# Linear attention on one core: another order of the same operations on four engines within each step

**Profile.** How to read it: one execution, slowest core, us unless ns; L and a number is a source line. 1 busy time by engine, 2 the same in 40 slices (tenths; PEclk the granted TensorE clock), 3 DMA queues, 4 the chain that set the end, 5 groups by cost and what they waited for, 6 DMA issues and landing times.

```text
span 1785.1 us, 65487 instructions
## 1 busy us (share of the span) xinstructions
PE 1571.5 (88%) x29500; PEld 1034.5 (58%) x29500; DVE 1172.0 (66%) x2212; ACT 748.2 (42%) x1390; POOL 445.1 (25%) x404
## 2 busy tenths in 40 slices
PE   7999959867899999899999999999998869988796
PEld 5666635534556665666666666566656644655553
DVE  5888744445877887786787788678768231444268
ACT  3344522253444445354444444434443131333357
POOL 4101000012522532451352344235234020100000
PEclk9899959967999999998999999899998679999899
DMA  3000001110000100000000000001000030000000
GB/s 93 1 2 1 1 18 31 60 56 3 24 12 4 32 12 24 12 12 24 13 12 24 13 12 32 4 12 33 12 4 12 3 90 24 1 1 1 1 1 25
DMA packets 24435, 33.62 MB, mean 19 GB/s; under 512 B 3955, under 2 KB 20323, under 8 KB 24163
## 3 DMA queue, kind: packets, MB, share of 16 engines
q1 hardware_dynamic: 24163, 29.49, 5.5%
HBM read 27.39 MB, written 1.05 MB: 16 GB/s over the span
## 4 chain that ended last, share of the span: by engine, by line
PE 66%; DVE 15%; POOL 8%; issue 7%; ACT 4%; DMA 0%; POOLq 0%; DVEq 0%; ACTq 0%; SPq 0%
PE ps L1205 10%; PE ps L1242 5%; POOL arena L1791 4%; PE ps L1229 4%; PE ps L1354 4%; PE ps L871 3%; PE ps L423 3%; PE ps L1374 3%; DVE arena L1858 3%; PE ps L435 2%; PE ps L1498 2%; DVE arena L1908 2%; PE ps L1283 2%; PE ps L1251 2%; PE ps L388 2%
## 5 line engine op out<-in xcount | busy, mean ns | idle before, releaser
L1858 DVE SCALAR_TENSOR_TENSOR arena<-arena,g_cw 128x512 f32<-128x512 f32 x336 | 328.7, 1017 | 15.5 <-ACT arena L1542 15.5
L1205 PE MATMUL ps<-x_T,g_kqv 128*128 128x512 f32 x448 | 244.6, 650 | 1.9 <-issue 1.3
L1541 ACT ACTIVATE arena<-ps 128x512 f32<-128x512 f32 x112 | 67.0, 598 | 242.6 <-PE ps L1205 239.4
L1242 PEld LDWEIGHTS ps<-arena 32*32 32x32 f32 x8192 | 83.9, 107 | 96.4 <-DVE arena L1918 52.5
L1229 PEld LDWEIGHTS ps<-arena 32*32 32x32 f32 x8192 | 82.3, 108 | 85.6 <-issue 40.7
L1242 PE MATMUL ps<-arena 32*32 32x16 f32 x8192 | 97.1, 182 | 39.1 <-issue 19.7
L1599 ACT ACTIVATE arena<-ps 128x384 f32<-128x384 f32 x80 | 37.6, 491 | 187.4 <-PE ps L1283 187.4
L1229 PE MATMUL ps<-arena 32*32 32x16 f32 x8192 | 93.4, 182 | 16.3 <-DVE arena L1913 7.3
L1354 PE MATMUL ps<-g_wg,x_T 128*128 128x384 f32 x256 | 102.3, 525 | 0.0
L681 DVE TENSOR_REDUCE arena<-ps 128x2 f32<-128x512 f32 x128 | 83.5, 682 | 25.2 <-PE ps L388 25.1
L1205 PEld LDWEIGHTS ps<-x_T,g_kqv 128*128 128x128 f32 x448 | 76.4, 197 | 40.2 <-issue 33.7
(11 more groups left out here) (342 smaller groups left out, 3310.8 us busy)
## 6 DMA issues: line engine op xcount, KB each, us to landing
g_kqv<-in_g_kqv SPq DMA_DIRECT2D x8, 896.0 KB, 4.6
g_wg<-in_g_wg SPq DMA_DIRECT2D x8, 384.0 KB, 3.0
g_wo<-in_g_wo SPq DMA_DIRECT2D x8, 384.0 KB, 3.0
m_wi<-in_m_wi SPq DMA_DIRECT2D x16, 128.0 KB, 2.2
arena<-in_f_w SPq DMA_DIRECT2D x2, 704.0 KB, 5.1
arena<-in_m_wgT SPq DMA_DIRECT2D x8, 176.0 KB
arena<-in_m_wuT SPq DMA_DIRECT2D x8, 176.0 KB
arena<-in_m_wdT SPq DMA_DIRECT2D x8, 176.0 KB
```

Source lines behind the costliest of these rows:

```text
L1205: ins = pe.matmul(p[:, :], g3_kqv[:, c, blk * P:(blk + 1) * P], h_T[:, c, i % 2 * 512:(i % 2 + 1) * 512] .rearrange("p (c b t) -> p b c t" ...
L1242: ins = pe.matmul(bank[1][r, u * 16:(u + 1) * 16], W_c[r, u, :], Yc[r, u, :], start=True, stop=True)
L1858: dve.scalar_tensor_tensor(y[:, m, :, :], x[:, m, :, tap:tap + S], g3_cw[:, i // 2, w + m, tap:tap + 1], y[:, m, :, :], ALU.mult, ALU.add) ...
```

**Timings so far.**

| | before |
|---|---|
| median of three runs | 1782.16 us |
| the profiled execution's own time | 1786.85 us |
| its span in the profile | 1785.1 us |
| TensorE matmul busy | 1571.5 us, 88% |
| VectorE busy | 1172.0 us, 66% |
| ScalarE busy | 748.2 us, 42% |
| GpSimd busy | 445.1 us, 25% |
| mean granted clock of TensorE | 0.933 of full speed |
| chain that ended last | TensorE 66%, VectorE 15%, GpSimd 8%, issue 7%, ScalarE 4% |

**Task.**

```python
def _L1_attn_ref(x, ...):                  # H, DK, DV = 32, 48, 96
...
    h = rmsnorm(x, rms1_w)
    q = short_conv(h @ Wq, conv_q_w).reshape(b, t, H, DK)     # four taps along time, then silu
    k = short_conv(h @ Wk, conv_k_w).reshape(b, t, H, DK)
    v = short_conv(h @ Wv, conv_v_w).reshape(b, t, H, DV)
    q, k = (l2norm(q), l2norm(k))
    g = -jnp.exp(A_log) * jax.nn.softplus(h @ Wa + dt_bias)
    beta = jax.nn.sigmoid(h @ Wb)
    o = gated_delta_rule(q, k, v, g, beta)
    gate = (h @ Wg).reshape(b, t, H, DV)
    o = rmsnorm(o, gnorm_w) * jax.nn.silu(gate)
    o = o.reshape(b, t, VD) @ Wo
    h2 = x + o
    ff = rmsnorm(h2, rms2_w)
    return h2 + jax.nn.silu(ff @ W1) * (ff @ W3) @ W2

    def step(S, inp):                      # in gated_delta_rule, scanned over time
        qt, kt, vt, gt, bt = inp
        S = S * jnp.exp(gt)[..., None, None]
        mem = jnp.einsum('bhk,bhkv->bhv', kt, S)
        delta = (vt - mem) * bt[..., None]
        S = S + jnp.einsum('bhk,bhv->bhkv', kt, delta)
        o = jnp.einsum('bhk,bhkv->bhv', qt * scale, S)
        return (S, o)
```

**Modification.** No operation is added, removed or altered. In each step the order of the operations in the lists of TensorE, ScalarE, VectorE and GpSimd is another one. On TensorE the gate projections run in the order 0, 3, 2, 1 (0, 2, 1, 3 before), the value projections in the order 2, 1, 0 (1, 0, 2), `exponents(0)` and one transpose of values stand before the first mask's matmuls, and the output transposes in the order 0, 2, 3, 1. On VectorE seven convolution passes instead of nine stand between the last level's transpose and `key_factors`, four more follow among the state operations, and at the end `query_factors` stands before `add_result(0)`. On ScalarE the squares of the outputs come first, the keys' second half before the first, and the silu of the queries later. On GpSimd `decay_state(1)` and the next step's `decays` stand before `scale_decays`. The lists of events and of bank slots, and the events that free weights for the next load, follow the new order. The diff, cut to the core (the other hunks change the lists of names, the middle of TensorE's and ScalarE's order in the same way, and the names of events waited for):

```diff
--- before.py
+++ after.py
@@ -1379,28 +1379,30 @@
                     exponents(1)
                 if back:
                     level_y(0, 0)
+                if front:
+                    exponents(0)
+                if back:
                     level_y(0, 1)
                 if front:
                     project("pk0", 0, 0)
-                    exponents(0)
-                if back:
+                if back:
+                    tok_v(3)
                     level_z(0, 0)
+                if front:
+                    project("pk0", 0, 1)
+                if back:
                     level_z(0, 1)
                     gates(0)
                 if front:
-                    project("pk0", 0, 1)
+                    project("pk1", 1, 0)
                 if back:
                     level_y(1, 0)
-                if front:
-                    project("pk1", 1, 0)
-                if back:
                     level_y(1, 1)
-                    tok_v(3)
+                    tok_v(1)
                 if front:
                     project("pk1", 1, 1)
                 if back:
                     level_z(1, 0)
-                    tok_v(1)
                     level_z(1, 1)
                 if front:
                     project("pq1", 3, 0)
...
                 if front:
-                    project("pq0", 2, 1)
-                    project("pv0", 4, 0)
+                    project("pv2", 6, 1)
+                    project("pv1", 5, 0)
                 if back:
                     level_z(3, 0)
                     level_z(3, 1)
                 if front:
+                    project("pv1", 5, 1)
+                    tok_kq("tkk1", 1, 0)
+                if back:
+                    last_y()
+                    gates(3)
+                if front:
+                    tok_kq("tkk0", 0, 0)
+                if back:
+                    last_z()
+                if front:
+                    project("pv0", 4, 0)
+                if outp:
+                    outputs_T(2)
+                if back:
+                    deltas(0)
+                if front:
                     project("pv0", 4, 1)
                 if back:
-                    last_y()
-                if front:
-                    tok_kq("tkk0", 0, 0)
-                    project("pv2", 6, 0)
-                if back:
-                    last_z()
-                if front:
-                    project("pv2", 6, 1)
-                    tok_kq("tkk1", 1, 0)
-                if back:
-                    deltas(0)
+                    outer(0)
+                if outp:
+                    outputs_T(3)
+                if back:
+                    from_state(1)
+                    inner(0)
                     gates(2)
+                    deltas(1)
...
                 load_exp_ln(act)
-                if back:
-                    inverse_norms()
-                if front:
-                    decays(1)
                 if outp:
                     out_squares()
+                if front:
+                    decays(1)
+                if back:
+                    inverse_norms()
                 if front:
                     decays(0)
                     after(act, "cc", i - 1)
                     spread("xk0", xk, yk, 0, 0)
                 if outp:
                     out_roots()
+                if front:
+                    spread("xk1", xk, yk, 1, 0)
                 if back:
                     after(act, "og1", j - 1)
                     gate(0)
...
@@ -1796,24 +1800,25 @@
 
                 if outp:
                     gated()
+                if front:
+                    clear_pad()
+                if back:
+                    diagonal_blocks()
+                if front:
+                    mask_decays()
+                if outp:
                     if k % 2 == 0:
                         weigh_outputs()
-                if front:
-                    clear_pad()
-                if back:
-                    diagonal_blocks()
-                if front:
-                    mask_decays()
-                    scale_decays()
                 if back:
                     decay_state(1)
                 if i + 1 < NI:
                     decays(i + 1)
                 if front:
+                    scale_decays()
+                if back:
+                    decay_state(2)
+                if front:
                     scale_keys()
-                if back:
-                    decay_state(2)
-                if front:
...
@@ -1883,7 +1888,7 @@
 
                 def key_factors():
                     hg, bp = i // 2, i % 2
-                    after(dve, "kd1", i)
+                    after(dve, "kd0", i)
...
                 if back:
                     mask(0)
+                if outp:
+                    out_means()
+                if back:
                     subtract(0)
                 if outp:
-                    out_means()
+                    normalise()
                 if back:
                     mask(1)
+                    values(3)
                 if front:
                     conv_k(0, 0)
-                if outp:
-                    normalise()
                 if back:
                     subtract(1)
-                    values(3)
                 if front:
                     conv_k(1, 0)
                 if back:
                     values(1)
+                    values(0)
                     mask(2)
                 if front:
+                    conv_k(1, 1)
+                    conv_q(1, 0)
+                if back:
+                    values(2)
+                    subtract(2)
+                if front:
+                    conv_k(1, 2)
                     conv_k(0, 1)
                 if back:
-                    values(0)
-                if front:
-                    conv_k(1, 1)
-                if back:
-                    subtract(2)
-                if front:
-                    conv_q(1, 0)
-                    conv_k(1, 2)
-                if back:
                     mask(3)
                 if front:
                     conv_k(0, 2)
-                if back:
-                    values(2)
+                    conv_q(1, 1)
+                if back:
                     subtract(3)
                 if front:
+                    conv_q(0, 0)
+                    conv_v(2, 0)
+                    conv_q(0, 1)
                     conv_v(1, 0)
-                    conv_q(0, 0)
                     conv_v(1, 1)
-                    conv_q(0, 1)
+                    conv_v(2, 1)
+                    conv_q(0, 2)
+                    key_factors()
+                if back:
+                    from_state(1)
+                if front:
                     conv_v(0, 0)
-                    conv_q(1, 1)
-                    conv_q(0, 2)
+                if back:
+                    queries_from_state(1)
+                if front:
+                    conv_v(1, 2)
+                if back:
+                    add_state(1)
+                if front:
                     conv_v(0, 1)
                     conv_q(1, 2)
-                    key_factors()
-                if back:
-                    from_state(1)
-                    queries_from_state(1)
-                if front:
-                    conv_v(1, 2)
-                    conv_v(2, 0)
-                if back:
-                    add_state(1)
-                if front:
-                    triangles(1)
-                if back:
+                if back:
+                    from_state(2)
                     add_output(1)
-                if front:
-                    matrices(1)
-                if back:
-                    from_state(2)
                     queries_from_state(2)
-                if front:
-                    conv_v(2, 1)
-                    matrices(0)
-                if back:
-                    add_state(2)
                 if outp:
                     add_result(1)
                 if front:
+                    triangles(1)
+                    matrices(1)
+                if back:
+                    add_state(2)
+                if front:
+                    matrices(0)
+                if back:
+                    from_state(3)
+                if front:
                     triangles(0)
-                if back:
-                    from_state(3)
+                    conv_v(2, 2)
+                    conv_v(0, 2)
+                if back:
+                    add_output(2)
                     queries_from_state(3)
                 if front:
-                    conv_v(2, 2)
-                if back:
-                    add_output(2)
-                if front:
-                    conv_v(0, 2)
                     pairs_T()
                 if back:
                     add_output(3)
+                if front:
+                    query_factors()
                 if outp:
                     add_result(0)
-                if front:
-                    query_factors()
 
```

(102 more changed lines are left out.)

37 lines of the change are left out of this document (9 added, 28 removed), and 26 rows, old and new, of tables (EVENTS, SLOTS).

**Estimate beforehand.** The prediction took TensorE as nearly full, with VectorE's way from the last triangle level to the matrix write short of slack. Per step 0.8 + 0.6 - 0.5 = +0.9 us, times 16 = +14 us: 1796 us, range 1765 to 1818.

**Effect.** New time over old: 1.0402, so slower.

The kernel became slower: 1858.28 us in the median of four runs (1850.38 to 1865.22), against 1786.45 us before; the ratio is 1.0402, 95% interval 1.0357 to 1.0448, 72 us.

What follows compares the result with a forecast made beforehand.

Steps and rivals of the forecast that it cites:

- The frame of it: Whole step: no instruction removed; a win only from roughly 4.6 us TensorE idle time, a loss where the loop runs through VectorE.
- The correction may come about 0.5 us sooner: VectorE after the last triangle level: seven convolution passes instead of nine let the state correction come about 0.5 us sooner.
- the one place where it already happened: VectorE's query-factor scaling, 2.11 us, ending with GpSimd's gated product; the result add behind it delays the next mask.
- The matrix write 0.8 us later per step: VectorE behind the correction: added passes and adds make the write of the next inverse's starting matrix 0.8 us later.
- The rival that was given for slower: Matrix write slips by all added VectorE work, 1.5 us or more per step; 1815 us; slower by over 1%: 0.33.
- The result add behind the query factors, +0.6 us: VectorE at the step's end: the 0.67 us add, hidden before, now delays the next mask, +0.6 us per step.
- Transposes of one value chunk within TensorE's wait for the mask, -0.5 us: TensorE before the mask's matmuls: the transposes fill part of its 1.19 us wait, saving 0.5 us per step.

**Why the prediction was wrong.**

The forecast was 1796 us with a range to 1818; the kernel took 1858.28 us. The frame of it held in part: no work was added, and 2.8 of the 4.14 us that a step lost were lost on the way from the last triangle level through the state correction to the matrix from which GpSimd builds the next inverse. But the forecast took that way to run through VectorE, and it runs through GpSimd and TensorE as well. The sizes did not hold.

**The main cause of the slowdown is the new order of GpSimd's list: it puts a 1.90 us product beside VectorE's small steps ahead of the state correction and holds them up. Next to it come two swaps on VectorE, a state add ahead of that matrix and the query factors ahead of a result add.** With GpSimd's old list put back the step fell from 67.17 to 64.86 us (1823.01 us in all, 35 us less); with the matrix alone ahead of the state add it fell to 65.57 us (1834.60 us); with these two and the order of the query factors undone it fell to 63.62 us (1797.39 us), against 63.03 us before the change. The first is the largest single part, 2.31 of 4.14 us. Each step time comes from one execution, with an error of about 0.5 us, so the order in size of the two swaps is not settled.

- **"The correction may come about 0.5 us sooner": the step that failed.** The sum counted convolution passes (seven instead of nine ahead of the state correction) and left GpSimd's list out of it. Yet that list had changed: a state scaling and the 1.90 us product for the next step's decays came to run beside the key factors. In a step of the new kernel VectorE's product on 16 elements per partition took 1.54 us instead of 0.18, and ended with GpSimd's product. The correction ended 14.1 us behind the last level's transpose there, 0.5 later than the 13.6 before; in the mean of fifteen steps it was 14.24 against 14.06. With GpSimd's old list it ended at 12.4: there the fewer passes brought 1.2 us and more. The prediction had read that the two engines hinder each other, from two rows, and used it only for the one place where it already happened.
- **The matrix write 0.8 us later per step: mis-sized.** It ended 27.6 us behind the transpose in the step shown, not 23.9, and 2.8 us later in the mean of fifteen. The 0.8 had no working behind it. The terms named for it were the correction 0.5 sooner, two more passes of about 1 us, the result add of 0.67 and a state add of about 0.55; they add up to 2.7. That this comes near the 2.8 is luck in part: only one more pass stands there (four where there were three), the correction came no sooner, and one delay was not counted. TensorE's list has four gate matmuls ahead of the state's product, and in the step shown the first state add waited 2.65 us for that product. Over fifteen steps such waits came to 31.8 us, against 0.2 before and none with the three parts undone. The rival that was given for slower, a slip of 1.5 us or more, was the right one and still too small.
- **TensorE's clock stayed out of the sum.** After a wait of 2.35 us for the correction its granted clock fell (0.64 in the mean of the next 4.3 us), and four gate matmuls took 2.35 us instead of 1.56. The Trainium skill, TensorE: Matmul & The Clock Gate, in the section "What's actually happening", ties the clock to how busy the engine has recently been; the trace agrees. Over fifteen steps TensorE was busy 24.9 us more with the same matmuls (901.56 against 876.67). When the one GpSimd product was moved behind the decay scaling, the wait shrank to 0.99 us, 15.7 us of this busy time went away, and the step lost 1.63 us. How much of it is the clock is open, as one kernel's executions differ in it too (0.924 to 0.935 in the new one).
- **The result add behind the query factors, +0.6 us: borne out.** Put ahead of them again it gave 0.68 us per step, about the length of the add; with the error of about 0.5 us this is agreement and no proof.
- **Transposes of one value chunk within TensorE's wait for the mask, -0.5 us: no gain seen.** No run had this alone. With the three parts undone, TensorE's waits ahead of the products that need the mask came to 21.6 us over fifteen steps against 32.3 before, so the wait was filled. Yet the four levels of the inverse, where this should pay, took 32.36 us against 31.60. That is 0.8 us more, and a step as a whole was still 0.59 us longer than before; what costs it was not tried.

The parts overlap: 2.31, 1.60 and 0.68 us were measured one by one, 3.55 together. GpSimd's new list put alone into the kernel before cost only 1.20 us: it delayed the correction by 1.9 us and the matrix's first use by 1.1, where in the new order 1.8 us of delay became 2.1. The same collision costs more in a loop that has no slack behind it.

**What to carry to other kernels.**

When the order of operations changes on several engines, lay VectorE's and GpSimd's lists side by side in time: a VectorE instruction with two SBUF inputs, and here also a tensor_scalar with one, however small, can last until a GpSimd instruction that started first has ended (0.18 us became 1.54). Such time is recorded as busy, so compare mean durations of the same instruction between two traces before looking at waits. Price an added wait of TensorE with the matmuls behind it, since after a wait of 2.35 us here the next ones were slower as well. And compare a stretch over all steps of a trace, not over one: here one step showed 3.7 us where the mean was 2.8.

**What the runs showed of the hardware.**

- A tensor_scalar on 16 elements per partition with one SBUF input took 0.18 us alone and up to 2.7 us beside a GpSimd product; before the change it already took 2.0 us in the mean at one place. A convolution pass (128x512, two SBUF inputs) took 0.71 us at the least and 2.50 at the most, in both kernels.
- Not every VectorE instruction is held: the reduction of the key squares took 0.94 us in the mean before and after, and the reciprocal on 16 elements took 0.253 to 0.255 us in all its sixteen places after the change, one of them begun inside a GpSimd product of 1.90 us.
- In the chain of waits a held instruction shows partly as "issue", for instance in the kernel after:

```profile
967.44 0.03 DVE arena L1913
967.48 1.20 issue
968.68 0.02 DVEq L1054
968.70 1.38 issue
970.08 0.68 DVE res L2015
```

The timeline gives the same 2.6 us as one busy instruction of 2.72 us; what held it was GpSimd's gated product, which is on neither row.
